# Cross attention on a context with its last row subtracted: taking the 257th key out of the loop

**Profile.** The page is one execution under the profiler, slowest core; times in us unless marked ns, Lnnn a source line. Parts: engine busy times, 40 slices in busy tenths (PEclk is TensorE's granted clock), DMA queues, the critical chain, the costliest instruction groups (busy, mean ns, idle before and its releaser), DMA issues. The chain is left out here.

```text
span 455.8 us, 13890 instructions
## 1 busy us (share of the span) xinstructions
PE 407.9 (89%) x4030; PEld 334.5 (73%) x4030; DVE 341.1 (75%) x1011; ACT 319.6 (70%) x900; POOL 195.6 (43%) x469
## 2 busy tenths in 40 slices
PE   2989999999999999999998889998789899999940
PEld 2567677777777777777775668788779899999930
DVE  5468888888888888888888468888869356555636
ACT  4578888888888888888886576765213677777524
POOL 1635555455555564455544101003001777776430
PEclk9999999999999999999999999999968999999975
DMA  6343133221333111111100000000100121111126
GB/s 178 81 141 124 37 94 90 86 86 37 95 86 87 35 46 35 35 35 37 43 0 2 1 0 2 1 1 1 70 24 3 54 56 54 48 54 48 37 63 244
DMA packets 21329, 25.66 MB, mean 56 GB/s; under 512 B 4593, under 2 KB 17841, under 8 KB 21169
## 3 DMA queue, kind: packets, MB, share of 16 engines
q1 hardware_dynamic: 18816, 21.04, 15.7%
q0 software_dynamic: 2048, 4.20, 3.0%
q10 hardware_dynamic: 432, 0.02, 0.1%
HBM read 21.05 MB, written 4.19 MB: 55 GB/s over the span
## 5 line engine op out<-in xcount | busy, mean ns | idle before, releaser
L406 ACT ACTIVATE PR<-PS,nmax 128x257 f32<-128x257 f32 x256 | 118.1, 475 | 32.7 <-DVE nmax L601 32.6
L601 DVE TENSOR_REDUCE nmax<-PS 128x1 f32<-128x257 f32 x256 | 90.5, 416 | 18.4 <-PE PS L906 17.7
L913 PE MATMUL PS<-I,PR 128*128 128x128 f32 x512 | 67.3, 275 | 0.0
L913 PEld LDWEIGHTS PS<-I,PR 128*128 128x128 f32 x512 | 58.6, 142 | 0.3 <-issue 0.3
L1123 PE MATMUL PS<-XGT,GU 128*128 (+1 forms) x468 | 58.7, 275 | 0.0
L303 POOL TENSOR_TENSOR O<-OM 128x64 f32<-128x64 f32 x64 | 20.4, 319 | 85.5 <-DVE OM L624 85.5
L1123 PEld LDWEIGHTS PS<-XGT,GU 128*128 128x128 f32 x468 | 55.4, 192 | 0.1
L353 POOL DMA_INDIRECT XG<-x_table,IDX x32 | 30.8, 962 | 49.5 <-DVE IDX L804 40.1
L406 ACT ACTIVATION_READ_ACCUMULATOR PR<-PS,nmax 128x1 f32 x256 | 51.9, 203 | 0.0
L928 PE MATMUL PS<-PT,KV 128*32 128x128 f32 x1024 | 41.6, 280 | 7.0 <-DVE PT L606 6.1
L906 PE MATMUL PS<-KV,QM 32*128 32x257 f32 x512 | 45.8, 427 | 1.3 <-ACT PR L406 0.7
(11 more groups left out here) (194 smaller groups left out, 800.5 us busy)
## 6 DMA issues: line engine op xcount, KB each, us to landing
CR<-ctxT SPq DMA_DIRECT2D x64, 128.0 KB, 2.1
WE<-w_experts SPq DMA_DIRECT2D x8, 576.0 KB, 3.8
Y<-y_table SPq DMA_DIRECT2D x4, 512.0 KB, 5.0
NAMES<-lanes SPq DMA_DIRECT2D x1, 1288.0 KB, 6.3
X<-x SPq DMA_DIRECT2D x4, 256.0 KB, 4.5
x_table<-xe SPq DMA_DIRECT2D x4, 256.0 KB, 2.3
out<-X SPq DMA_DIRECT2D x4, 256.0 KB, 2.3
XG<-x_table,IDX POOLq DMA_INDIRECT x32, 2.6
```

Of the source, the lines that this page charges most:

```text
L406: a.activation(PR[:, j % 2, gr, 0:S], src, ACT.Exp, bias=bias, accum_out=rsum[:, j % 2, gr:gr + 1]).then_inc(exped, 1)
L601: v.tensor_reduce(nmax[:, gr:gr + 1], bank[gr][:, 0:S], AX.X, ALU.max, negate=True).then_inc(max_ready, 1)
L913: ins = t.transpose(bank[4 + ch][:, 128 * gr:128 * gr + 128], PR[:, j % 2, gr, KC * ch:KC * ch + KC], I128[:, :])
```

**Starting point.**

| | us |
|---|---|
| time, median of three runs | 457.99 (456.48 to 459.35) |
| time of the profiled execution | 457.58 |
| its span, first to last instruction | 455.8 |
| PE busy over the span | 407.9 (89%) |
| DVE busy | 341.1 (75%) |
| ACT busy | 319.6 (70%) |
| POOL busy | 195.6 (43%) |

**Reference program.**

```
v = values @ Wv.T    k = keys @ Wk.T    q = layernorm(x) @ Wq.T     # 16 heads of 8
attn = softmax(q k / sqrt(8))           # over 257 context rows
x = x + (attn v) @ Wo.T + bo
```

**Patch.** POOL subtracts the last context row, a column of `CL`, from each loaded `CR[j]` in place (`shift_context`), one step after the load is due and one step before PE projects it; PE's projection now waits for that instead of for the load. The key of row 257 is then zero: column 256 of `KV` is cleared once at the start. `last_key`, its transpose (L920), DVE's L624, the copy of the last key (L286), the projection of the last keys (L874) and ACT's wait for `last_ready` go. Once for each unit POOL adds the last values `VL` of its four sequences to the whole of `OT`, in place, after the last sum of the unit, and `project_out` waits for that.

```diff
-                g.tensor_copy(KV[:, j, 0, S - 1:S], LP[:, 0, bass.ds(k, 1)])
...
-            def last_key(k, j):
-                g.wait_ge(i_spread, k + 1)
-                g.tensor_tensor(PL[:, j % 2, :, :], RI[:, j % 2, :, :], bc(PR[:, j % 2, :, S - 1:S], [128, G, L]), ALU.mult).then_inc(last_ready, 1)
+            def shift_context(k, j, unit):
+                g.wait_ge(in_ctx[j], 16 * unit + 16)
+                g.tensor_tensor(CR[:, j, :], CR[:, j, :], bc(CL[:, bass.ds(k, 1)], [128, 2 * KC]), ALU.subtract).then_inc(shifted, 1)
             def sum_heads(k, j, unit):
...
                 g.tensor_tensor(OT[:, L * j:L * j + L], O2[:, 0, :], O2[:, 1, :], ALU.add).then_inc(o_summed, 1)
+                if j == 3:
+                    g.wait_ge(o_summed, k + 1)
+                    own = OT[:, :].rearrange("p (b q) -> p b q", b=4)
+                    g.tensor_tensor(own, own, bc(VL[:, bass.ds(k - 3, 4)].unsqueeze(2), [128, 4, L]), ALU.add).then_inc(o_shifted, 1)
             def step(k, j, unit, last=False):
                 spread_inverses(k, j)
-                last_key(k, j)
                 if not last:
                     mask_queries(k + 4, j)
+                    shift_context(k + 4, j, unit + 1)
                 if not isinstance(k, int) or k >= 1:
                     sum_heads(k - 1, (j - 1) % 4, unit - (j == 0))
+            g.memset(KV[:, :, 0, S - 1:S], 0.0).then_inc(last_zeroed, 1)
+            g.wait_ge(in_last, 16)
+            for j in range(4):
+                shift_context(j, j, 0)
             g.memset(KB[:, :, :, :, :], 0.0).then_inc(b["zeroed"], 1)
...
-            a.activation(LP[:, :, :].rearrange("p c b -> p (c b)"), bank[6][:, 0:2 * B], ACT.Copy).then_inc(last_copied, 1)
+            a.activation(VL[:, :], bank[6][:, 0:B], ACT.Copy).then_inc(last_copied, 1)
...
-                    a.wait_ge(last_ready, k - 1)
...
                 v.tensor_tensor(OM[:, :, :], bank[7][:, 384:512].rearrange("p (h q) -> p h q", h=G), RM[:, :, :],
-                                ALU.mult).then_inc(o_scaled, 1)
-                v.wait_ge(o_scaled, k + 1)
-                v.scalar_tensor_tensor(out=OM[:, :, :], in0=bank[7][:, 256:384].rearrange("p (h q) -> p h q", h=G), scalar=LP[:, 1, bass.ds(k, 1)],
-                                       in1=OM[:, :, :], op0=ALU.mult, op1=ALU.add).then_inc(o_masked, 1)
+                                ALU.mult).then_inc(o_masked, 1)
...
-            t.matmul(bank[6][:, 0:B], WkS[:, :], CL[:, :], start=True, stop=True)
-            t.matmul(bank[6][:, B:2 * B], WvS[:, :], CL[:, :], start=True, stop=True).then_inc(last_proj, 1)
+            t.matmul(bank[6][:, 0:B], WvS[:, :], CL[:, :], start=True, stop=True).then_inc(last_proj, 1)
...
             def project(k, j, unit):
-                t.wait_ge(in_ctx[j % 4], 16 * (unit + j // 4) + 16)
+                t.wait_ge(shifted, k + 1)
...
-                t.wait_ge(last_ready, k + 1)
-                t.transpose(bank[7][:, 256:384], PL[:, j % 2, :, :].rearrange("p g r -> p (g r)"), I128[:, :]).then_inc(r_turned, 1)
...
             def project_out(unit):
-                t.wait_ge(o_summed, 4 * unit + 4)
+                t.wait_ge(o_shifted, unit + 1)
```

More of the change, by code:

```diff
@@ L86, in build @@
         CL = sb("CL", [128, B], F32, first)
-        LP = sb("LP", [128, 2, B], F32, first)
-        PL = sb("PL", [128, 2, G, L], F32, first)
+        VL = sb("VL", [128, B], F32, first)
         nmax = sb("nmax", [128, G], F32, first)
@@ L170, in build @@
         scores, max_ready, exped, sums_inv = sem("scores"), sem("max_ready"), sem("exped"), sem("sums_inv")
-        last_ready = sem("last_ready")
+        shifted, last_zeroed, o_shifted = sem("shifted"), sem("last_zeroed"), sem("o_shifted")
         in_last, last_proj, last_copied = (sem(n) for n in ("in_last", "last_proj", "last_copied"))
@@ L174, in build @@
             sem("i_spread"), sem("r_turned"), sem("r_copied"))
-        pv_done, o_scaled, o_masked, o_halved, o_summed, wo_done, x1_ready = (sem("pv_done"), sem("o_scaled"), sem("o_masked"), sem("o_halved"),
+        pv_done, o_masked, o_halved, o_summed, wo_done, x1_ready = (sem("pv_done"), sem("o_masked"), sem("o_halved"),
             sem("o_summed"), sem("wo_done"), sem("x1_ready"))
@@ L917, in turn_inverses @@
                 t.wait_ge(i_spread, k + 1)
-                t.transpose(bank[7][:, 0:128], RI[:, j % 2, :, :].rearrange("p g r -> p (g r)"), I128[:, :])
-                t.wait_ge(last_ready, k + 1)
-                t.transpose(bank[7][:, 256:384], PL[:, j % 2, :, :].rearrange("p g r -> p (g r)"), I128[:, :]).then_inc(r_turned, 1)
+                t.transpose(bank[7][:, 0:128], RI[:, j % 2, :, :].rearrange("p g r -> p (g r)"), I128[:, :]).then_inc(r_turned, 1)
             def weigh(k, j):
@@ L950, in _ @@
             t.wait_ge(q_scaled, 4)
+            t.wait_ge(last_zeroed, 1)
             score(0, 0)
```

**Outcome.** The edit saved 2.8% of the run time.

The changed kernel takes 445.12 us (443.75 to 446.05, four runs) against 457.63 for the one before (456.48 to 459.35, four runs): a ratio of 0.9719, 95% interval 0.9687 to 0.9751. The forecast was 445.5. The profiled execution has a span of 443.1 us, 12.7 less.

What follows compares the result with a forecast made beforehand. The prediction took PE's queue, with the exponentials' loop right under it, to bound the attention steps. From 457.58 it took 11.1 (loop), 0.7 (end) and 0.3 (start), giving 445.5 us, range 442.0 to 451.0.

Steps and rivals of the forecast that it cites:

- PE's queue and the exponentials' loop: Attention step: PE's own work, 3.35 us, and score-maximum-exponentials-next score, 3.25 to 3.35, both limit it; after the change 3.24 and 3.27.
- L: Handover from the last exponential's sum to PE's next score load; taken as 0.14 us, bounds 0.12 and 0.22.
- The transpose counts by spacing, 0.11: PE's loop step: dropping the transpose of `PL` saves 0.11 us, its spacing to the next matmul, not its 0.27 duration.
- Rival 2: PE's loop: the transpose is worth its full 0.27 us, `project_out` step 3.34, time 443.3; chance 0.08.
- DVE's step frees `weigh`: Loop: without DVE's second step on `OM`, the copy `weigh` waits for comes 0.44 us earlier.
- The waits of 0.10 and 0.34 in two steps of a turn are covered by that: Loop: the 0.44 us freed on DVE removes both of PE's `weigh` waits in a turn of four steps.
- The 0.44: DVE's loop path: time saved by dropping the second step on `OM`, taken from start to start (153.87, 154.31).
- POOL's work costs nothing in the loop: Loop: POOL's subtraction, 0.61 us, and its addition to `OT` stay hidden; POOL's step about 2.1 of 3.3 us.
- Rival 4: Loop: POOL becomes the pace if a subtraction takes over 1.66 us; at 2.0, time 476; chance 0.04.
- Nothing, or up to 1 if the cover fails: Start: cost in us of POOL's four early subtractions delaying `KB` and `CKB`, covered by 3.23 us of POOL idle time.
- rival 3: Start: early subtractions shut DVE out, four times 0.61, 2.4 us before the first score; time 447.9; chance 0.05.
- The end, 0.7: Last chain after the loop: DVE's step twice (0.88) and transpose three times (0.33), less 0.50 for the addition: 0.7 us gained.

Runs made afterwards that it cites:

- e4_two_turns_less: Changed kernel with two of the eight transposes of the probabilities left out in the loop's steps (output changes); 443.73 us.
- e2_turn_back: Changed kernel with one more transpose of `RI`, unread, written where that of `PL` went; 449.63 us.
- e3_dve_back: Changed kernel with DVE's second step on `OM` put back with a factor of zero, without the transpose; 450.98 us.
- e5_pool_x2: Changed kernel with one more POOL subtraction of 128x256, into a scratch tile, in every step but the last four; 449.23 us.
- e0_after: The changed kernel unaltered, run again beside the follow-ups; 445.12 us, ratio 0.9734 to the kernel before.
- e8_both_back_column: Changed kernel with transpose and DVE's second step on `OM` put back, its factor from a column of `VL` chosen by step number; 461.17 us.
- e7_both_back: Changed kernel with a transpose and DVE's second step on `OM` (times zero) both put back; 458.33 us.

**Why the prediction was right.**

1. **PE's queue and the exponentials' loop stand together under the step: right.** 3.35 fell to 3.23 and the `project_out` step to 3.50, as worked out. Mis-sized was L, taken as 0.14: it is 0.11 in the changed kernel and 0.06 when PE waits (`e4_two_turns_less`), so that the exponentials allow 3.19 and PE's 3.24 sets the plain steps. With that the working gives 41 x 3.24 + 49.0 = 181.8, measured 181.62: nearly the whole miss of 1.5 us in this term.
2. **The transpose counts by spacing, 0.11: right**, shown by `e2_turn_back` (+0.11 in each of four positions). Rival 2 falls.
3. **DVE's step frees `weigh`: right for the larger wait.** `e3_dve_back` brings that one back (0.26 to 0.33), not the wait of 0.10 in the first step of a turn. "The waits of 0.10 and 0.34 in two steps of a turn are covered by that" gave all of it to DVE's step; the smaller wait came from DVE's idle 0.21 ahead of its first step on `OM`, whose cause the runs did not find. The 0.44 was short of what DVE saved, since it ran to the start of the second step and not to the copy: by the copy it is 0.5.
4. **POOL's work costs nothing in the loop: right**, with room for another 0.57 (`e5_pool_x2`). Rival 4's mechanism is real, and its pace is 1.56 + 0.57 for each subtraction, so with three extra it decides.
5. **"Nothing, or up to 1 if the cover fails" at the start: wrong.** The cover looked at was POOL's idle time; what failed was DVE. The start should have gained 0.3 and lost 0.54 (2.28 in `e0_after`, where PE's half pace added to it), and one of the prediction's own signs of being wrong, an `XL` step beyond 0.4 us, came five times. The evidence relied on, even durations of L581 beside POOL's three operations at 10.71, was too weak: those work on 8 columns, and in the changed kernel, where they start at 13.59, the steps from 13.7 on take 335 to 370 ns as well. The trace of before did hold a sign elsewhere: beside POOL's masking of the queries a small DVE step, of another kind, took 0.38 where the one ahead of it took 0.17 (rows below). The rule weighed and given a chance of 0.05, that the two engines shut each other out (the Trainium skill, "SBUF — State Buffer", Who interferes with whom), is what the trace shows: steps of 335 to 370 ns apart from the subtractions and the clearing of `KB`, 604 to 1109 beside them. Its price was not the 2.4 of rival 3, which took the whole of each subtraction: one DVE step gets through for each of POOL's operations, so that each of the five costs DVE some 0.32 and not 0.61. The 16 steps took 1.6 longer (5.81 against 4.19), and PE's saved projection gave some of it back.

```profile
15.34 0.17 DVE L594 TENSOR_TENSOR cosT<-cosT,small 128x16 f32<-128x16 f32 x1
15.37 0.41 POOL L287 TENSOR_TENSOR QM<-XL,HM 128x128 f32<-128x128 f32 x1
15.43 0.38 DVE L595 TENSOR_TENSOR sinT<-sinT,small 128x16 f32<-128x16 f32 x1
```

6. **The end, 0.7: mis-sized.** 1.5 was gained, but the terms worked out (DVE's step twice, the transpose three times, the addition of 0.50, which `project_out` waits for at 240.80) are only about 0.3 of it: 0.26 up to the eight last turns (236.03 to 248.63, then 223.82 to 236.16) and 0.02 behind the last turn of `RI` (252.19 to 255.03, then 238.50 to 241.32). The 1.22 between comes nearly all from PE's own pace: the eight turns take 1.91 us before and 1.04 after, the `weigh` behind them 0.98 and 0.65. The clock granted to PE fell from 2.4 to 1.2 GHz before and stayed at 2.4 after (windows of before, then of the changed kernel; the clock is third from the end):

```profile
248.00:250.00 2.00, 2.00 (x25) 1.80 (x17) 0.99 (x4) 0.71 (x2) 0.77 (x2) 0.65 0.00 0
250.00:252.00 2.00, 1.69 (x21) 1.23 (x19) 0.54 (x1) 1.42 (x4) 0.57 (x2) 0.50 0.00 0
```

```profile
236.00:238.00 2.00, 1.48 (x19) 1.28 (x19) 1.18 (x3) 0.84 (x4) 0.57 (x2) 1.00 0.00 0
```

Ahead of those turns and the `weigh` in front of them PE had been idle for 1.96 us before and 1.71 after. This repeats: in all ten profiles without DVE's second step on `OM` that idle time is 1.50 to 1.72 us and the clock stays up; in the four with it, 1.95 to 2.06 us, the clock fell in three (before, `e3_dve_back`, `e8_both_back_column`) and stayed up in one (`e7_both_back`). So in these runs the fall goes with DVE's second step, though not every time; no run changed the idle time alone.

**What to carry to other kernels.**

Where one engine's queue and a latency loop both end a step, work out both and take the higher: here each gave the step to a few hundredths, and the busy share of any engine would not have. An operation moved to an idle engine is not free just because that engine has time: look at which engine it runs beside, and at the start as well as in the loop; moving four subtractions behind 16 normalising steps brought the first score 1.0 to 1.3 us ahead of the earliest without it, though what of that reaches the time is not settled. To see whether cover holds, add one more of the hidden operation, and then three.

**What was not expected of the hardware.**

- DVE steps from SBUF to SBUF with a single tensor input stretch from 335 to 346 ns to 604 to 1109 ns beside POOL subtractions of 128x256 and a clearing of 128x512, one DVE step to each POOL operation, while the maxima, which read PSUM, stay at 416 and 417 ns on average with and without it.
- At the start PE's records show half pace (0.42 for a turn that takes 0.27 later) while the granted clock reads 1.00; when this ends differs from run to run by some 3 us or more.
- Behind the attention the same code takes 200 to 204.5 us, a spread of more than most of the effects measured here.
